# The expert stage of a two-layer decoder: one chain over all places against two half-size chains in half-precision terms

**Trace summary.** How to read it: one execution, slowest core, us unless ns; L and a number is a source line. 1 busy time by engine, 2 the same in 40 slices (tenths; PEclk the granted TensorE clock), 3 DMA queues, 4 the chain that set the end, 5 groups by cost and what they waited for, 6 DMA issues and landing times. The chain is left out here.

```text
span 858.6 us, 19301 instructions
## 1 busy us (share of the span) xinstructions
PE 655.4 (76%) x7876; PEld 473.9 (55%) x7876; DVE 581.3 (68%) x1186; ACT 439.6 (51%) x680; POOL 343.7 (40%) x315
## 2 busy tenths in 40 slices
PE   7996799999998405892779798979798835988442
PEld 2332477777787204561557697847697822444232
DVE  3896677786865684327769769369877464676686
ACT  5662688686875102121469663468853422555143
POOL 6695396565555520000649700039810012443000
PEclk9899899999999755696689899989999966899685
DMA  6464200000000000000000000000000006000000
GB/s 231 181 224 128 53 2 3 3 3 2 3 3 3 6 0 1 9 11 0 0 2 2 2 2 2 3 0 2 2 2 2 2 24 196 2 2 1 1 0 24
DMA packets 20405, 24.44 MB, mean 28 GB/s; under 512 B 4232, under 2 KB 16720, under 8 KB 20320
## 3 DMA queue, kind: packets, MB, share of 16 engines
q1 hardware_dynamic: 19888, 23.22, 8.3%
q10 hardware_dynamic: 432, 0.01, 0.0%
HBM read 20.54 MB, written 2.69 MB: 27 GB/s over the span
## 5 line engine op out<-in xcount | busy, mean ns | idle before, releaser
L672 POOL TENSOR_TENSOR probs_lo<-probs,probs_hi 128x768 f16<-128x768 f32 x64 | 105.1, 1644 | 69.4 <-ACT probs L862 62.1
L919 DVE TENSOR_REDUCE max_cols<-banks 128x2 f16<-128x768 f32 x64 | 61.6, 962 | 19.9 <-PE banks L749 19.7
L861 ACT ACTIVATE probs_hi<-banks 128x768 f16<-128x768 f32 x64 | 51.8, 810 | 25.5 <-PE banks L771 25.1
L2336 ACT ACTIVATE n_probs<-banks 128x1024 f32<-128x1024 f32 x32 | 32.7, 1023 | 39.5 <-PE banks L2259 39.4
L2376 DVE TENSOR_REDUCE n_max_cols<-banks 128x4 f32<-128x1024 f32 x32 | 39.1, 1221 | 20.4 <-PE banks L2235 19.1
L2204 POOL TENSOR_TENSOR n_max_diag<-n_identity_h,n_max_cols 128x512 f16<-128x512 f16 x32 | 33.2, 1039 | 46.5 <-DVE n_max_cols L2376 46.5
L862 ACT ACTIVATE probs<-banks 128x768 f32<-128x768 f32 x64 | 51.5, 805 | 0.0
L1503 POOL TENSOR_TENSOR g_diag_products<-g_probs,identity_two 128x512 f32<-128x512 f32 x32 | 40.6, 1270 | 21.1 <-ACT g_probs L1817 13.0
L790 PE MATMUL banks<-values_hi,probs_hi 128*128 128x65 f16 x384 | 42.2, 195 | 6.7 <-DVE out_normal L936 3.8
L1496 POOL TENSOR_TENSOR g_values_lo<-g_values,g_values_hi 128x512 f16<-128x512 f32 x16 | 18.0, 1124 | 68.1 <-DVE g_values L1931 68.1
L1612 PE MATMUL banks<-g_values_hi,g_probs_cols_hi 128*128 128x65 f16 (+1 forms) x384 | 41.8, 199 | 2.8 <-DVE g_probs_cols_lo L1942 2.2
(11 more groups left out here) (484 smaller groups left out, 2192.9 us busy)
## 6 DMA issues: line engine op xcount, KB each, us to landing
c_wide<-ssm_c_rows SPq DMA_DIRECT2D x8, 512.0 KB, 3.9
abs_z<-ssm_c_rows SPq DMA_DIRECT2D x4, 512.0 KB, 4.3
soft_tail<-ssm_c_rows SPq DMA_DIRECT2D x4, 512.0 KB, 4.4
nk_terms<-narrow_parts SPq DMA_DIRECT2D x2, 512.0 KB, 3.9
nq_terms<-narrow_parts SPq DMA_DIRECT2D x2, 512.0 KB, 4.7
narrow_parts<-nk_parts SPq DMA_DIRECT2D x6, 128.0 KB, 3.5
narrow_parts<-nq_parts SPq DMA_DIRECT2D x6, 128.0 KB, 3.1
x_rows<-in_x_dram SPq DMA_DIRECT2D x1, 512.0 KB, 4.4
```

The source lines that it names most:

```text
L672: nc.gpsimd.tensor_tensor(flat(e_lo[n % 3][:]), flat(e[n % 2][:]), flat(e_hi[n % 3][:]), ALU.subtract)\
L861: nc.scalar.activation(e_hi[n % 3][:], banks_of(("unit", n))[:, :, 0:KEYS], ACT.Exp, scale=DK ** -0.5)
L919: nc.vector.tensor_reduce(max_col[n % 2][:].rearrange("p (h n) -> p h n", h=2)[:, :, 0], row_banks[:, :, 0:KEYS], AX.X, ALU.max, negate=Tr ...
```

**Starting point.**

| what | value |
|---|---|
| median of 3 runs | 861.3 us (859.86 to 866.16) |
| the profiled execution | 860.42 us, span 858.6 us |
| busy in the span: PE, weight loads, DVE, ACT, POOL | 655.4, 473.9, 581.3, 439.6, 343.7 us |
| mean granted clock of TensorE | 0.869 of full speed |
| slices 14 to 16 of 40 (from 0; 300.5 to 364.9 us), granted clock in tenths | 5, 5, 6 |
| same slices, PE busy in tenths | 0, 5, 8 |

**Computes.**

```python
# x: (T=4 sequences as "time" s, B=256 places, C=128), H=16 heads of D=8
qkv = x @ in_proj_w.T + in_proj_b
scores = jnp.einsum('tbhd,sbhd->bhts', q, k) * scale      # 4 x 4 for each place and head
attn = jax.nn.softmax(scores, axis=-1)
ctx = jnp.einsum('bhts,sbhd->tbhd', attn, v).reshape(T, B, C)
h = _layernorm(x + ctx @ out_w.T + out_b, ln1_g, ln1_b)
probs = jax.nn.softmax(flat @ router_w.T + router_b, axis=-1)   # flat = h, 1024 rows
_, top_i = jax.lax.top_k(probs, 2)
assign = jnp.max(top_i, axis=-1)
for e in range(8):
    he = jax.nn.gelu(flat @ w1[e].T + b1[e], approximate=False)
    oe = he @ w2[e].T + b2[e]
    out = jnp.where((assign == e)[:, None], oe, out)
return _layernorm(h + moe_out, ln2_g, ln2_b)              # then x = layernorm(x + this)
```

**Patch.** The stage handles the places as two halves of 4 tiles each, with most steps of one half written between those of the other. The products of q, k, v, of the router and of the experts are each three f16 products (high by high, low by high, high by low part); GpSimd makes the parts of the weights during memory attention, and the bias of q, k, v is one more product. The sums of the value products over the 4 sequences are TensorE products with the identity, which also turn the rows into columns. The expert's mask is no longer multiplied in after the gelu: a product adds -32768 to the hidden columns of rows that chose another expert, ahead of the gelu. ScalarE takes each gelu twice, once to f16 and once to f32, and GpSimd subtracts to get the low part. The loops over experts are written out, 8 experts of one half and then 8 of the other, and all first matrices are loaded ahead. The multiplication by the norms' gains is put into other instructions.

```diff
+                if n == 16:
+                    g.expert.wait(pool)
+                if n >= 16 and n % 2 == 0 and (n - 16) // 2 < g.expert.PARTS:
+                    g.expert.make_part(pool, (n - 16) // 2)
...
+    def make_part(self, pool, k):
+        nc = self.nc
+        front, back = slice(0, EXPERTS // 2), slice(EXPERTS // 2, EXPERTS)
+        pieces = [
+            (self.w_in_hi[:], self.w_in_lo[:], self.w_in[:]),
+            (self.w_route_hi[:], self.w_route_lo[:], self.w_route[:]), (self.b2_hi[:], self.b2_lo[:], self.b2[:]),
+            (self.w1_hi[:, front], self.w1_lo[:, front], self.w1[:, front]),
+            (self.w1_hi[:, back], self.w1_lo[:, back], self.w1[:, back]),
+            (self.w2_hi[:, front], self.w2_lo[:, front], self.w2[:, front]),
+            (self.w2_hi[:, back], self.w2_lo[:, back], self.w2[:, back]),
+        ]
+        pool.wait_ge(self.parts_ready, k)
+        if k < len(pieces):
+            hi, lo, w = pieces[k]
+            ins = nc.gpsimd.tensor_copy(hi, w)
+        elif k == self.PARTS - 1:
+            ins = nc.gpsimd.tensor_copy(self.b_in_parts[:], self.b_in[:])
+        else:
+            hi, lo, w = pieces[k - len(pieces)]
+            ins = nc.gpsimd.tensor_tensor(lo, w, hi, ALU.subtract)
+        ins.then_inc(self.parts_ready, 1)
...
+            def values_odd(hf):
+                pool.wait_ge(weights_ready, hf + 1)
+                if hf:
+                    pool.wait_ge(mixed_psum, hf)
+                for t in range(1, N, 2):
+                    value_products(nc.gpsimd, hf, t).then_inc(vprod_pool, 1)
...
+            def hidden_low(m):
+                pool.wait_ge(he_ready, m + 1)
+                if m >= 3:
+                    pool.wait_ge(w2_done, m - 2)
+                nc.gpsimd.tensor_tensor(he_lo[m % 3][:], he[m % 2][:], he_hi[m % 3][:], ALU.subtract).then_inc(lo_ready, 1)
+            for m in range(ITEMS):
+                hidden_low(m)
...
+            pe.wait_ge(bias_parts_ready, 1)
+            for i in range(HALVES * N):
+                hf, t = i // N, i % N
+                if t == 0:
+                    pe.wait_ge(x_lo_ready, hf + 1)
+                if i >= 4:
+                    pe.wait_ge(qkv_ready, i - 3)
+                dst = bank[i % 4][:, 0:3 * D]
+                nc.tensor.matmul(dst, part_64[:], given.b_in_parts[:], start=True, stop=False)
+                nc.tensor.matmul(dst, xt_hi[:, hf, tile(t)], given.w_in_hi[:], start=False, stop=False)
+                nc.tensor.matmul(dst, xt_lo[:, hf, tile(t)], given.w_in_hi[:], start=False, stop=False)
+                nc.tensor.matmul(dst, xt_hi[:, hf, tile(t)], given.w_in_lo[:], start=False, stop=True).then_inc(qkv_psum, 1)
+            def mix(hf):
+                for t in (0, 2, 1, 3):
+                    pe.wait_ge(vprod_pool if t % 2 else vprod_dve, 2 * hf + t // 2 + 1)
+                    for s in range(N):
+                        ins = nc.tensor.matmul(mix_bank[hf][:, tile(t)], vprod[t][:, s, :], g.ident[:],
+                                               start=(s == 0), stop=(s == N - 1))
+                ins.then_inc(mixed_psum, 1)
...
+            def second_bias(hf):
+                pe.wait_ge(mask_cols_ready, hf + 1)
+                for t in range(N):
+                    for b2 in (given.b2_hi, given.b2_lo):
+                        nc.tensor.matmul(mix_bank[hf][:, tile(t)], mask_cols[:, hf, tile(t)], b2[:],
+                                         start=(t == 0 and b2 is given.b2_hi), stop=False, skip_group_check=True)
+            def hidden(m):
+                hf, e = m // EXPERTS, m % EXPERTS
+                if m >= 3:
+                    pe.wait_ge(he_ready, m - 2)
+                dst = bank[m % 3]
+                nc.tensor.matmul(dst, given.w1_hi[:, e, :], ht_hi[:, hf, :], start=True, stop=False)
+                nc.tensor.matmul(dst, given.w1_hi[:, e, :], ht_lo[:, hf, :], start=False, stop=False)
+                nc.tensor.matmul(dst, given.w1_lo[:, e, :], ht_hi[:, hf, :], start=False, stop=False)
+                if e == 0:
+                    pe.wait_ge(others_ready, hf + 1)
+                    pe.wait_ge(const_done, 2)
+                nc.tensor.matmul(dst, pick[:, e, :], others[:, hf, :], start=False, stop=True).then_inc(he_psum, 1)
+            def outputs(m):
+                hf, e = m // EXPERTS, m % EXPERTS
+                pe.wait_ge(lo_ready, m + 1)
+                for t in range(N):
+                    dst = mix_bank[hf][:, tile(t)]
+                    for i, (left, w2) in enumerate(((he_hi, given.w2_hi), (he_hi, given.w2_lo), (he_lo, given.w2_hi))):
+                        ins = nc.tensor.matmul(dst, left[m % 3][:, tile(t)], w2[:, e, :], start=False,
+                                               stop=(e == EXPERTS - 1 and i == 2), skip_group_check=True)
+            for hf in range(HALVES):
+                mix(hf)
+                out_product(hf)
+            for hf in range(HALVES):
+                turn_h(hf)
+                route(hf)
+            turn_mask(0)
+            second_bias(0)
+            for m in range(ITEMS + 2):
+                if m < ITEMS:
+                    hidden(m)
+                if m == 4:
+                    turn_mask(1)
+                    second_bias(1)
+                if m >= 2:
+                    outputs(m - 2)
...
+            def gelus(m):
+                act.wait_ge(he_psum, m + 1)
+                if m >= 2:
+                    act.wait_ge(lo_ready, m - 1)
+                if m >= 3:
+                    act.wait_ge(w2_done, m - 2)
+                bias = b1[:, m % EXPERTS:m % EXPERTS + 1]
+                nc.scalar.activation(he_hi[m % 3][:], bank[m % 3], ACT.Gelu, bias=bias)
+                nc.scalar.activation(he[m % 2][:], bank[m % 3], ACT.Gelu, bias=bias).then_inc(he_ready, 1)
+            def finish(hf):
+                act.wait_ge(shift_ready, hf + 1)
+                for t in (2, 3):
+                    nc.scalar.activation(x_half(hf)[:, t, :], rsd[:, hf, t, :], ACT.Identity, bias=shift[:, hf, t:t + 1],
+                                         scale=rstd[:, hf, t:t + 1])
+            copy_mixed(0)
+            root(0, 0)
+            copy_mixed(1)
+            split_h(0)
+            root(0, 1)
+            split_h(1)
+            exps(0)
+            exps(1)
+            for m in range(ITEMS):
+                gelus(m)
+                if m == 11:
+                    root(1, 0)
+                if m == 13:
+                    root(2, 0)
+                if m == 14:
+                    finish(0)
+            root(1, 1)
+            root(2, 1)
+            finish(1)
...
+            def values_even(hf):
+                dve.wait_ge(weights_ready, hf + 1)
+                if hf:
+                    dve.wait_ge(mixed_psum, hf)
+                for t in range(0, N, 2):
+                    value_products(nc.vector, hf, t).then_inc(vprod_dve, 1)
...
+            def first_norm_begin(hf):
+                dve.wait_ge(y_psum, hf + 1)
+                dve.wait_ge(x_biased, hf + 1)
+                steps.step(nc.vector.tensor_tensor(flat(rsd[:, hf]), flat(x_out[:, hf]), y_bank[hf], ALU.add))
+                statistics(hf)
+                less_mean(hf, 0)
+            def first_norm_end(hf):
+                inverse_root(0, hf)
+                for t in range(N):
+                    ins = nc.vector.scalar_tensor_tensor(h[:, hf, t, :], u[:, hf, t, :], rstd[:, hf, t:t + 1],
+                                                         gain[:, 1, :], ALU.mult, ALU.add)
+                ins.then_inc(h_ready, 1)
...
+            def mask_rows(hf):
+                dve.wait_ge(maskt_psum, hf + 1)
+                nc.vector.tensor_copy(mask_cols[:, hf, :], y_bank[hf][0:EXPERTS, :]).then_inc(mask_cols_ready, 1)
+                dve.wait_ge(mask_cols_ready, hf + 1)
+                nc.vector.tensor_scalar(others[:, hf, :], mask_cols[:, hf, :], -FAR, FAR, ALU.mult, ALU.add)\
+                    .then_inc(others_ready, 1)
+            def last_norms(hf):
+                dve.wait_ge(w2_done, EXPERTS * (hf + 1))
+                steps.step(nc.vector.tensor_tensor(flat(rsd[:, hf]), flat(h[:, hf]), mix_bank[hf], ALU.add))
+                statistics(hf)
+                less_mean(hf, 2)
+                inverse_root(1, hf)
+                dve.wait_ge(x_biased, 3)
+                for t in range(N):
+                    steps.add(nc.vector.scalar_tensor_tensor(rsd[:, hf, t, :], u[:, hf, t, :], rstd[:, hf, t:t + 1],
+                                                             x_half(hf)[:, t, :], ALU.mult, ALU.add))
+                steps.settle()
+                statistics(hf)
+                inverse_root(2, hf)
+                nc.vector.scalar_tensor_tensor(shift[:, hf], mv[:, hf, :, 0], -1.0, rstd[:, hf], ALU.mult, ALU.mult)\
+                    .then_inc(shift_ready, 1)
+                dve.wait_ge(shift_ready, hf + 1)
+                for t in (0, 1):
```

(226 more changed lines are left out.)

230 lines of the change are left out of this document (58 added, 172 removed).

**After the run.** Run time went down by 3.2%.

The new kernel takes 835.15 us (median of 4 runs, 833.33 to 835.92) against 862.07 us before (859.86 to 866.16): a ratio of 0.9683, 95% interval 0.9651 to 0.9715. The profiled execution took 835.13 us with a span of 833.3 us.

The account below looks back on a forecast made before the run. The prediction took a serial chain, one engine after the other on all eight tiles, to bound the kernel where the change acts. 20 plus 7 less 4 made 23 us less: 838 us, range 827 to 849.

Parts of the forecast that it names:

- the overlap of two half-size chains: Expert stage: one half's steps run beside the other half's work; the prediction put the gain here, 23 us less in sum.
- Ahead of the loop: 20 us forecast: From the stage's start to the expert loop's start: about 51 us instead of 71, so 20 us less.
- The sums on TensorE: Ahead of the loop: sums over sequences leave VectorE; 16 f32 products per half at 0.43 us, nearly 7 us a half.
- The loop: 4 us longer forecast: Expert loop: 16 half-size items of 2.2 us, 35 us in all, plus about 5 us, so 4 us more than before.
- a slow start and waits: Expert loop: about 5 us for the slow clock at its start and waits at its end.
- GpSimd's low part: Expert loop: GpSimd's subtraction for the low part, 1.12 us an item, fits underneath TensorE's products.
- The last norms: 7 us forecast: Behind the loop: only one half's norms remain exposed, about 7 us instead of 13.8 us, so 7 us less.
- fewer passes over the rows: Last norms behind the loop: fewer passes over the rows, counted within the about 7 us left exposed.
- The way to the other side: Small f16 products cost two load times, f32 sums two passes: loop 19 us more, start 14 us, 871 us; slower 0.03.
- The weight splits in memory attention: Memory attention: GpSimd's added splitting of weights hides in its idle time; other stages otherwise keep their work.

**Why the prediction was right, and which terms were off.**

**The main cause.** The forecast was 838 us, from 20 us gained ahead of the loop, 7 us behind it and 4 us lost in it; 835.15 us were measured, and 25.4, 6.2 and 4.0 us of the stage. The prediction put the gain into the overlap of two half-size chains, and that is the larger part of it. With the same operations, but each step done for both halves before the next (and buffers enough for both), the kernel took 849.37 us against 835.15 us, and the stage 108.85 us against 93.89 us. The order is therefore worth 15.0 us of the 27.6 us by which the stage fell, more than half. Ahead of the loop it removes VectorE's idle time: 28.7 us before, 22.4 us with the steps in line (61.65 less 39.22), 9.9 us with the two chains. Behind the loop it takes away 6.6 us of norms, and in the loop it costs 7.1 us. The granted clock ahead of the loop rose with it, from 0.65 to 0.72, and its share isn't separated. The Trainium skill, "Perfetto Trace Analysis", section "Optimization Strategy", says that interleaving regimes bound by different engines may improve performance; the runs agree with it here, by those 15.0 us.

**The rest of the change is worth the other 12.6 us.** Of its steps, the sum over sequences was measured by itself: put back on VectorE, with the two chains in place, it took the kernel to 843.92 us and the stage up by 5.9 us, for 7.7 us of work. It need not be worth the same without the chains. What is left, such as the choice ahead of the gelu, the bias of q, k, v as a product, the f16 second bias and the gains inside other instructions, was not separated.

**Ahead of the loop: 20 us forecast, 25.4 us measured.** Both halves had been followed as one sum, so the missing 5.4 us can't be put to one term. The sums on TensorE were mis-sized in it, at 0.43 us a product and nearly 7 us a half: they took 5.8 us in the first half, and 4.4 us in the second (309.04 to 313.46 us), where the granted clock was 1.00. But this doesn't explain the 5.4 us, since no wait of VectorE for these sums or for the output product behind them stands among its waits. The 0.43 us itself was luck: it is the mean record of one pass, an f32 product stands in the trace as two, and these overlap, so that the 8 output products before took 3.71 us, 0.46 us each.

**The loop: 4 us longer forecast, 4.0 us measured, by errors that cancel.** That is luck. An item, one expert for one half, was taken as 2.2 us, with a weight load of 98 ns as the price of each small product. It takes 1.74 us, since these products follow each other at 0.057 us with the loads beneath them. The Trainium skill, "TensorE: Matmul & The Clock Gate", section "Back-to-back issue gap", states some 81 ns for a sustained product of 128 columns and some 131 ns for one of 512; the trace differs on both, 57 ns and about 215 ns. So 16 items come to 27.8 us instead of 35 us, and 12.2 us stand where the forecast had 5 us for a slow start and waits. Of these, 4.6 us are waits for the low part, and 1.9 us are the second half's mask and bias between two items (341.14 to 343.06 us), which the forecast didn't name. An estimated 3.9 us are the slow start: up to 343.74 us the loop takes 13.15 us, of which that mask and bias, five times 1.06 us of hidden products and three times 0.68 us of small ones, as at the fast clock, explain 9.3 us. The last 1.8 us weren't put to a cause.

**GpSimd's low part was said to fit underneath, and mostly did.** It takes 1.16 us of an item of 1.74 us. It came 1.5 and 2.7 us late where ScalarE, which feeds it, changed function tables for the first half's norms, and 0.5 us late at the last item; with these norms behind the loop TensorE's wait fell from 4.6 to 0.9 us.

**The last norms: 7 us forecast, 6.2 us measured**, 13.81 to 7.60 us. Hiding one half is the cause: with the first half's norms behind the loop too, 14.56 us lie there, and the kernel takes 840.29 us, though the loop is then 4.6 us shorter. The forecast's fewer passes over the rows didn't show: VectorE is busy for 13.38 us with these norms of both halves, and was for 12.84 us before.

**The way to the other side did not come**: two load times for each small product of the loop and 14 us for second passes of the f32 sums. At 0.057 us a product the twelve small products of an item cost 0.7 us. The f32 sums do have two passes, 32 records for the 16 products of a half, but these follow each other at 0.14 to 0.18 us and not at 0.43 us. The f16 terms bought nothing in the second product all the same: with it in f32 the kernel took 834.18 us.

**The weight splits in memory attention were forecast to hide, and the traces agree.** The stage starts 1.5 us later than before, but 1.2 us of that stand in the trace ahead of memory attention (59.70 against 58.50 us for the same GpSimd product), so 0.3 us are left that could be theirs, from one execution of each kernel.

**What to carry to other kernels.**

Where one engine carries a chain and idles at each turn through other engines, read its idle time in that stretch first: two half-size chains in turn can take most of it out, here 18.8 us together with the cheaper steps, 12.5 us by order alone. Move to an idle engine what stands on the busy one without gaps (sums of 7.7 us gave 5.9 us). Before hiding a tail under a loop, count what it puts into the loop's engines: of 7.0 us hidden, 4.6 us came back in the loop. Splitting an f32 product into f16 terms is no gain by itself: here three terms in place of one f32 product left the time where it was (835.15 against 834.18 us). And take the price of a product from the spacing of its starts, not from the length of its record or of its weight load.

**What the runs showed of the hardware that was not expected.**

**One VectorE instruction of 0.35 us took 2.43 us beside GpSimd.** The first line gives the least, median and greatest duration in ns of the 16 instructions that write the scaled rows, and the lines of the timeline below it show where the long one lies: four of them took 3.22 us while GpSimd added one row of the norms' parameters to all rows of `x_rows` for 2.41 us, and 1.14 us in the next turn.

```profile
L1393 DVE SCALAR_TENSOR_TENSOR ffn_scaled<-ffn_rows,ffn_mean_var,norm_gains x16: 339/346/2430, 312.6 to 373.6; 128x128 f32<-128x128 f32 x16
```

```profile
312.57 3.22 DVE L1393 SCALAR_TENSOR_TENSOR ffn_scaled<-ffn_rows,ffn_mean_var,norm_gains 128x128 f32<-128x128 f32 x4
312.71 2.41 POOL L1159 TENSOR_TENSOR x_rows<-x_rows,norm_gains 128x1024 f32<-128x1024 f32 x1
...
319.08 1.14 DVE L1393 SCALAR_TENSOR_TENSOR ffn_scaled<-ffn_rows,ffn_mean_var,norm_gains 128x128 f32<-128x128 f32 x4
```

These 2.1 us lie on the engine that carries the chain. The Trainium skill, "SBUF — State Buffer", section "SBUF: two separate sides", says that a VectorE instruction with two inputs in SBUF and a GpSimd instruction that reads SBUF take a shared port pair as an exclusive lock, for the whole instruction; the long duration agrees with that. So do the other runs. With each step done for both halves and a buffer for each, the same GpSimd addition was over at 315.47 us, before the first of these instructions, and none of the 16 was long:

```profile
L1370 DVE SCALAR_TENSOR_TENSOR ffn_scaled<-ffn_rows,ffn_mean_var,norm_gains x16: 345/347/348, 323.2 to 385.5; 128x128 f32<-128x128 f32 x16
```

With the second product in f32 the two lay side by side again, and the longest took 2.44 us. No run moved the addition and nothing else.

**A change of function tables held ScalarE for its load and little more.** Between the gelu's end and the root's start lie 1.31 us:

```profile
355.94 0.68 ACT L1311 ACTIVATE hidden<-banks,b_cols 128x512 f32<-128x512 f32 x1
356.63 1.28 ACT L1293 ACT_TABLE_LOAD   x1
357.93 0.20 ACT L1293 ACTIVATE ffn_std<-ffn_var_eps 128x4 f32<-128x4 f32 x1
```

The Trainium skill, "ScalarE: Activation LUTs", section "What ACT_TABLE_LOAD costs", states 1283 ns for the load, which the trace confirms, and a further 1380 ns of draining, which doesn't show here.

**The loop starts at the slow clock.** From 330.59 to 340.00 us TensorE was busy throughout, at a granted clock of 0.54, so nearly at the lower of its two levels (1.2 and 2.4 GHz); in the 23.24 us ahead of it the engine had been busy for 11.13 us, at a granted clock of 0.74. The hidden products of each of the first three items take 1.93 us (330.59 to 332.52 us), and 1.06 us at the fast level (343.74 to 344.80 us), so these three items alone lose 2.6 us.

```profile
330.59:340.00 9.41, 9.41 (x40) 3.39 (x40) 2.10 (x18) 5.68 (x9) 3.46 (x3) 0.54 0.01 3
340.00:370.67 30.67, 25.27 (x233) 14.83 (x230) 9.62 (x35) 23.33 (x35) 15.09 (x13) 0.93 0.01 1
```
